# The row maxima of an attention group are split into three bfloat16 parts on GpSimd instead of VectorE

## The chip, the cores and the metric

The kernel runs on one core of a Trainium2 chip. The metric is the device time of one execution in microseconds (us). The core has a matrix engine (TensorE, PE in the profile, its weight loads PEld), three engines for everything else (VectorE or DVE, ScalarE or ACT, GpSimd or POOL), and a queue for DMAs (SyncE, SP). Each engine works through its own instructions in the order in which they are written; engines wait for each other by semaphores.

## The reference

A transformer block with modulation from a condition `L0_c`, over 4 batches of 1024 tokens with 256 features and 16 heads of 16:

```
h = layernorm(x) * (1 + ca) + sa
scores = Q K^T / sqrt(16);  probs = softmax(scores);  column 0 of probs is halved
x = x + ga * (probs V  Wo^T + bo)
h = layernorm(x) * (1 + cb) + sb
for each of the 4 batches, in order:         # the recurrence runs over axis 0
    f, i = sigmoid(h wf + c uf + bf), sigmoid(h wi + c ui + bi)
    c = f * c + i * tanh(h wc + c uc + bc)
x = x + gb * tanh(h wo + c_final uo + bo)
```

What matters here is the softmax: it needs the maximum of every row of scores (one row per query and head) before the exponentials.

## The kernel before

A batch is worked through in 64 steps: 8 groups of two heads, and in each group 8 tiles of 128 tokens (`hp, kt = divmod(i, KT)`). Every step does, on TensorE, in this order: four tiles of transposed scores (`exponents`, line 462), four tiles of plain scores for their maxima (`max_scores`, line 439), and the weighing of the values with the probabilities of two steps before (`weigh_values`, line 481). ScalarE takes the exponentials (line 697). VectorE takes the maximum of each plain tile (`maximum`, line 814). Plain scores have three banks, so TensorE can be at most three tiles ahead of VectorE. The plain scores run 13 steps (`LEAD`) ahead of the transposed ones.

The maximum does not come in as a bias. Since the transposed scores have the keys on the partitions, the negative maximum is added by the matmul itself, as three extra rows of the query operand. Its float32 value is split into three bfloat16 parts for that. Per group, around step `kt` = 3:

- `split_maxima` stage 0 (line 822): VectorE combines the half maxima of the group that is to come into `neg_max`, 128 x 16, ahead of the four maxima of step 3;
- stage 1, behind these maxima: high part (line 828) and rest (line 830); stage 2, at the start of step 4: middle part (line 834) and low part (line 836), which increments `max_split`;
- TensorE, at the end of step 4, waits for `max_split` and transposes the parts (`fill`, "maxT", line 545);
- ScalarE copies them out (`max_rows`, line 714), and two DMAs of SyncE (`place_maxima`, line 1365) put them into the ring of operands, `stack`; the first transposed scores of the next group wait for these DMAs (`max_loaded`).

Batches are interleaved: while batch b has its attention, the projections of batch b + 1 and all that follows the attention in batch b - 1 are spread over the steps, at places given by a plan (`ph.at`): "norm" (normalising a group's output), "oT", "wo", "hT", "qk", "v", "h2T", "gate", "pre". `first` is the phase of batch 0, `mid(b)` those of batches 1 and 2, `last` that of batch 3; `before` stands ahead of batch 0 and has one split of maxima of its own, written apart.

GpSimd's loop is `steps` (line 1262). For each step it does what the plan has for it: splitting a tile into a high and a low part for TensorE (`split`, lines 1153 and 1155; `split_half_tile`, lines 1162 and 1164), adding the residual (line 1242), and so on. In batch 0, at step 36 (`PREPARE_POST`, line 1267), it prepares all that batch 1 needs first: it splits eight weight matrices (`split_weights`, lines 1172 and 1174), fills the cell (line 1200) and limits the gates (`limit_gates`, lines 1210 to 1218, ending in `mod_ready`). It waits for its weights, for the first products with the cell's start value and for the rows of gates, all of them from the time ahead of batch 0.

The lines of batch 0's steps 35, 36 and 43 on GpSimd, and the maxima on VectorE, are those that the change touches.

Of the kernel before, what the change touches and what calls it, by code (L numbers as in the profile page):

```python
# [21 lines left out]
ALU = mybir.AluOpType  # L22
# [10 lines left out]
GROUPS = HEADS // 2  # L33
KT = L // P
# [187 lines left out]
def maxima_run(ph, i):  # L222

    return ph.qkv or i < STEPS - LEAD


def wait_past(eng, sem, value):

    if not isinstance(value, int) or value > 0:
        eng.wait_ge(sem, value)  # L230


def adaln_layer(nc, x, w_all, cols_in, rows_in, cT, wmod_in, pieces, x1_spill, pre_spill, out):
    ctx = ExitStack()
    with ctx:
        def sb(name, shape, dt=F32):
            return ctx.enter_context(nc.sbuf_tensor(name, shape, dt))[:]
# [4 lines left out]
        def sem(name):  # L242
            return ctx.enter_context(nc.semaphore(name))
# [28 lines left out]
        neg_max = sb("neg_max", [P, 2, TT])  # L272
        max_rest = sb("max_rest", [P, 2, TT])
        max_parts = sb("max_parts", [P, 2, 3, TT], BF16)
# [68 lines left out]
        max_seq = sem("max_seq")  # L343
        max_split = sem("max_split")
        max_loaded = sem("max_loaded")
# [43 lines left out]
        before, first, mid, last, after = phases()  # L389
# [415 lines left out]
        def _(dve):  # L805
# [11 lines left out]
            def split_maxima(ph, hp, stage):  # L817

                g = GROUPS * ph.b + hp + 1
                if stage == 0:  # L820
                    dve.wait_ge(scores_used, 32 * (g + 1))
                    v.tensor_reduce(neg_max[:, :, :], max_half[:, (hp + 1) % 2, :].rearrange(
                        "p (h q k) -> p h q k", h=2, k=2), AX.X, ALU.max, negate=True).then_inc(max_seq, 1)
                elif stage == 1:
                    dve.wait_ge(max_seq, 4 * g + 1)

                    wait_past(dve, max_loaded, 32 * g)
                    v.tensor_copy(max_parts[:, :, 0, :], neg_max[:, :, :]).then_inc(max_seq, 1)
                    dve.wait_ge(max_seq, 4 * g + 2)
                    v.tensor_tensor(max_rest[:, :, :], neg_max[:, :, :], max_parts[:, :, 0, :],  # L830
                                    ALU.subtract).then_inc(max_seq, 1)
                else:
                    dve.wait_ge(max_seq, 4 * g + 3)
                    v.tensor_copy(max_parts[:, :, 1, :], max_rest[:, :, :]).then_inc(max_seq, 1)
                    dve.wait_ge(max_seq, 4 * g + 4)
                    v.tensor_tensor(max_parts[:, :, 2, :], max_rest[:, :, :], max_parts[:, :, 1, :],
                                    ALU.subtract).then_inc(max_split, 1)

            def norm_stats(which, src, tiles):
                for n in tiles:  # L840
                    one = v.bn_stats(stats[:, which, n, :], src[:, n, :])
                if tiles[-1] % 4 == 3:
                    one.then_inc(stats_ready[which], 1)
# [159 lines left out]
            def steps(ph):  # L1003
                for i in range(STEPS):
                    hp, kt = divmod(i, KT)
                    of_next = ph.qkv or hp < GROUPS - 1
                    if kt == 3 and of_next:
                        split_maxima(ph, hp, 0)
                    if kt == 4 and of_next:
                        split_maxima(ph, hp, 2)  # L1010
                    if maxima_run(ph, i):
                        for n in range(4):
                            maximum(ph, i, n)
                    if kt == 3 and of_next:
                        split_maxima(ph, hp, 1)
                    if i in ph.at:
                        evacuate(ph, *ph.at[i])

                    if ph.qkv and i == 4:
                        dve.wait_ge(xn_in, 16 * (ph.b + 1))  # L1020
                    if ph.qkv and 4 <= i < 8:
                        norm_stats(0, xn, [2 * (i - 4), 2 * (i - 4) + 1])
                    if ph.qkv and i in (8, 9):
                        norm_moments(0, ph.b + 1, i - 8)
                    if ph.qkv and i in NORM1_APPLY:
                        norm_apply(0, ph.b + 1, xn, pair_of_tiles(i, NORM1_APPLY))

                    if ph.post and i in NORM2_STATS:
                        stats_after_attention(ph, NORM2_STATS.index(i))
                    if ph.post and i in NORM2_MOMENTS:  # L1030
                        norm_moments(1, ph.b - 1, NORM2_MOMENTS.index(i))
                    if ph.post and i in NORM2_APPLY:
                        if ph.qkv:
                            dve.wait_ge(act_read, ph.read("hT", 3))
                        norm_apply(1, ph.b - 1, x1, pair_of_tiles(i, NORM2_APPLY))
                    name, k = ph.at.get(i - 1, (None, 0))
                    if name == "gate" and k % 3 == 0:
                        keep_cell(ph, k // 3)
                    if name == "gate" and k % 3 == 2:
                        sum_gates(ph, k // 3)  # L1040
# [53 lines left out]
            for i in range(STEPS - LEAD, STEPS):  # L1094
                hp, kt = divmod(i + LEAD, KT)
# [48 lines left out]
        def _(pool):  # L1144
            g = nc.gpsimd
# [111 lines left out]
            def halve_cell(ph, th):  # L1257
                pool.wait_ge(gate_sum, 4 * (ph.b - 1) + 2 * th + 2)
                g.tensor_scalar(cell[:, :, th * HALF:(th + 1) * HALF], cell_sum[:, :, :], 0.5, 0.0, ALU.mult,  # L1259
                                ALU.add).then_inc(cell_ready, 1)  # L1260

            def steps(ph):
                for i in range(STEPS):
                    name, k = ph.at.get(i, (None, 0))
                    if ph.post and i == 1:
                        bias_residual(ph)
                    if not ph.post and i == PREPARE_POST:
                        pool.wait_ge(rest_in, 32)
                        pool.wait_ge(w_split, 2)
                        split_weights(1)  # L1270
                        pool.wait_ge(full, before.full("from_c0", GATES - 1))
                        split_weights(2)
                        start_cell()
                        limit_gates()
                    if name == "qk":
                        split(ph, k)
                    if name in FEATURES:
                        split_half_tile(ph, name, k)
                    if name == "wo":
                        add_residual(ph, k)  # L1280
                    if ph.qkv and i in (8, 9):
                        inverse_deviation(0, ph.b + 1, i - 8)
                    if ph.post and i in NORM2_MOMENTS:
                        inverse_deviation(1, ph.b - 1, NORM2_MOMENTS.index(i))
                    name, k = ph.at.get(i - 1, (None, 0))
                    if name == "gate" and k % 6 == 5:
                        advance_cell(ph, k // 6)
# [232 lines left out]
```

## Time and profile before

| | |
|---|---|
| three runs | 1100.76, 1110.22, 1111.13 us; median 1110.22 us |
| profiled execution | 1114.24 us, of which span 1112.4 us |
| busy: PE, DVE, ACT, POOL | 93%, 78%, 59%, 26% of the span |
| VectorE, maxima (line 814) | 643.7 us in 1024 instructions, 683 ns each |
| VectorE, idle ahead of line 814 | 150.6 us, 150.0 us of it released by TensorE's scores (line 439) |
| TensorE, idle ahead of line 439 | 30.9 us, 27.1 us of it released by VectorE's maxima (line 814) |

The profile is of one execution. Busy times overlap between engines. The granted clock is the TensorE clock that the chip allowed, as a share of full speed: 1.00 is 2.4 GHz and 0.50 is 1.2 GHz. Batch 0's steps begin at about 90 us, batch 1's at about 300, batch 2's at about 537, batch 3's at about 791 us.

### The profile page before, as it was taken

The numbers are of one execution on the slowest core, as the hardware profiler recorded it, in microseconds if no ns is written. First come the engines' busy times: TensorE is split into PE (matmuls) and PEld (weight loads), VectorE is DVE, ScalarE is ACT, GpSimd is POOL, SyncE is SP. The second block draws the span as 40 slices with busy tenths as digits, with TensorE's granted clock in tenths as the row PEclk, the third lists the DMA queues.
The fourth block names the chain that finished last, engine by engine and source line by source line (L and its number), as shares of the span: only waits on it lengthen the run. The fifth ranks groups of instructions, "written<-read, shape, count | busy, mean of one in ns | idle before, by whom it ended". The sixth has DMA issues, their size and how long they took to land.

```text
span 1112.4 us, 16601 instructions
## 1 busy us (share of the span) xinstructions
PE 1037.9 (93%) x5840; PEld 517.9 (47%) x5840; DVE 864.4 (78%) x1658; ACT 658.2 (59%) x1231; POOL 284.9 (26%) x280
## 2 busy tenths in 40 slices
PE   5999999999899999999899999999999999999892
PEld 4654344433344444444344454555344335554771
DVE  6468987888889888888889887686688997622668
ACT  3104687677765767767657767555576776566231
POOL 4110043980133441100433412010330002103424
PEclk9755999999989999999989999999799999999995
DMA  6823114121410241121412421011211110004303
GB/s 235 164 85 72 32 50 143 50 55 49 125 28 16 106 135 31 55 64 44 111 29 68 125 86 55 17 58 34 73 31 67 30 31 1 21 20 156 120 19 132
DMA packets 58147, 78.57 MB, mean 71 GB/s; under 512 B 20816, under 2 KB 39120, under 8 KB 57040
## 3 DMA queue, kind: packets, MB, share of 16 engines
q1 hardware_dynamic: 57872, 77.11, 23.1%
q8 instruction: 47, 0.77, 0.3%
q10 hardware_dynamic: 192, 0.39, 0.3%
q14 instruction: 36, 0.29, 0.1%
HBM read 44.97 MB, written 27.26 MB: 65 GB/s over the span
## 4 chain that ended last, share of the span: by engine, by line
PE 73%; DVE 21%; issue 2%; DMA 2%; ACT 0%; DVEq 0%; ACTq 0%; SPq 0%; POOL 0%
PE acc L481 18%; PE scoresT L462 15%; PE scores L439 13%; DVE max_half L814 13%; PE scoresT L496 5%; PE scoresT L498 4%; PE scoresT L497 4%; PE scoresT L506 2%; PE scoresT L515 2%; PE scoresT L508 2%; PE scoresT L507 2%; PE scoresT L542 1%; PE scores L496 1%; DVE xn L859 1%; PE scores L498 1%
## 5 line engine op out<-in xcount | busy, mean ns | idle before, releaser
L814 DVE TENSOR_REDUCE max_half<-scores 128x1 f32<-128x512 f32 x1024 | 643.7, 683 | 150.6 <-PE scores L439 150.0
L697 ACT ACTIVATE probs<-scoresT 128x512 f32<-128x512 f32 x1024 | 549.5, 598 | 219.9 <-PE scoresT L462 219.7
L439 PE MATMUL scores<-stack 48*128 48x512 f32 x1024 | 300.7, 445 | 30.9 <-DVE max_half L814 27.1
L481 PE MATMUL acc<-probs,v_now 128*32 128x512 f32 x2048 | 280.8, 621 | 0.4 <-ACT probs L697 0.4
L462 PE MATMUL scoresT<-stack 51*128 51x512 f32 x1024 | 268.3, 496 | 0.2 <-ACT probs L697 0.2
L462 PEld LDWEIGHTS scoresT<-stack 51*128 51x128 f32 x1024 | 104.3, 188 | 266.0 <-ACT probs L697 216.1
L439 PEld LDWEIGHTS scores<-stack 48*128 48x128 f32 x1024 | 148.3, 196 | 110.7 <-DVE max_half L814 99.2
L481 PEld LDWEIGHTS acc<-probs,v_now 128*32 128x32 f32 x2048 | 40.8, 109 | 77.8 <-issue 50.3
L496 PE MATMUL scoresT<-f_hi,w_hi 128*128 128x512 f32 x134 | 62.4, 466 | 4.2 <-DVE f_lo L884 4.2
L1162 POOL TENSOR_SCALAR f_hi<-whole 128x512 fp32r<-128x512 f32 x36 | 22.8, 633 | 169.3 <-ACT whole L730 120.2
L1259 POOL TENSOR_SCALAR cell<-cell_sum 128x1024 f32<-128x1024 f32 x6 | 6.3, 1047 | 197.5 <-DVE cell_sum L909 197.5
L498 PE MATMUL scoresT<-f_hi,w_lo 128*128 128x512 f32 x134 | 56.1, 419 | 0.0
L497 PE MATMUL scoresT<-f_lo,w_hi 128*128 128x512 f32 x134 | 55.9, 417 | 0.0
L758 ACT ACTIVATE gates<-scoresT,cols 128x512 f32<-128x512 f32 x24 | 16.5, 689 | 53.7 <-PE scoresT L498 53.7
L506 PE MATMUL scoresT<-w_hi,f_hi 128*128 128x256 f32 x160 | 48.2, 301 | 0.0
L1153 POOL TENSOR_SCALAR parts<-whole 128x512 fp32r<-128x512 f32 x28 | 17.4, 621 | 119.3 <-ACT whole L739 111.5
L1164 POOL TENSOR_TENSOR f_lo<-whole,f_hi 128x512 fp32r<-128x512 f32 x36 | 46.1, 1281 | 3.0
L739 ACT ACTIVATE whole<-scoresT,cols 128x512 f32<-128x512 f32 x31 | 21.3, 688 | 42.3 <-PE scoresT L498 42.3
L507 PE MATMUL scoresT<-w_lo,f_hi 128*128 128x256 f32 x160 | 44.5, 278 | 0.0
L508 PE MATMUL scoresT<-w_hi,f_lo 128*128 128x256 f32 x160 | 44.5, 278 | 0.0
L1225 POOL TENSOR_TENSOR rstd<-var_eps,minus_half 128x4 f32<-128x4 f32 x16 | 16.4, 1022 | 103.7 <-DVE var_eps L853 103.3
L496 PEld LDWEIGHTS scoresT<-f_hi,w_hi 128*128 128x128 f32 x134 | 27.0, 202 | 27.9 <-issue 19.8
(196 smaller groups left out, 1035.3 us busy)
## 6 DMA issues: line engine op xcount, KB each, us to landing
stack<-halves SPq DMA_DIRECT2D x378, 64.0 KB, 2.8
halves<-parts SPq DMA_DIRECT2D x32, 512.0 KB, 2.8
x<-in_x SPq DMA_DIRECT2D x4, 1024.0 KB, 7.0
xn<-in_x SPq DMA_DIRECT2D x3, 1024.0 KB, 5.6
x_spill<-x SPq DMA_DIRECT2D x3, 1024.0 KB, 4.4
pre_spill<-attn SPq DMA_DIRECT2D x12, 256.0 KB, 2.0
stack<-pre_spill SPq DMA_DIRECT2D x3, 1024.0 KB, 7.1
probs<-x_spill SPq DMA_DIRECT2D x12, 256.0 KB, 9.8
```

The lines of the kernel that those rows point to most:

```text
L439: mm(scores[m % BANKS][:, :], q_of(slot, h)[0:STACK, kt * P:(kt + 1) * P], k_of(slot, h)[0:STACK, kh * HALF:(kh + 1) * HALF], start=True, ...
L462: mm(take_turn(ph, 4 * i + n)[:, :], k_of(slot, h)[0:ROWS, kt * P:(kt + 1) * P], q_of(slot, h)[0:ROWS, qh * HALF:(qh + 1) * HALF], start=T ...
L481: one = mm(acc[j:j + 32, :], v_now[:, kt, head * VW:head * VW + 32], probs[:, step % (LAG + 1), h, qh * HALF:(qh + 1) * HALF], start=(kt = ...
L496: mm(dst, w1, hi[:, dt, :], start=begin, stop=False)
L497: mm(dst, w1, lo[:, dt, :], start=False, stop=False)
L498: one = mm(dst, w2, hi[:, dt, :], start=False, stop=end)
L506: mm(by_token(dst)[:, c, :], f_hi[:, dt, t], w_hi[:, u, dt, :], start=(dt == 0), stop=False)
L507: mm(by_token(dst)[:, c, :], f_hi[:, dt, t], w_lo[:, u, dt, :], start=False, stop=False)
L508: one = mm(by_token(dst)[:, c, :], f_lo[:, dt, t], w_hi[:, u, dt, :], start=False, stop=(dt == DT - 1))
L697: run(probs[:, step % (LAG + 1), h, qh * HALF:(qh + 1) * HALF], scoresT[ph.turn(m)[0]], ACT.Exp).then_inc(exp_done, 1)
L814: v.tensor_reduce(max_half[:, hp % 2, col:col + 1], scores[m % BANKS][:, :], AX.X, ALU.max).then_inc(scores_used, 1)
L1164: g.tensor_tensor(f_lo[:, dt, half], whole[:, k % 2, :], f_hi[:, dt, half].bitcast(F32), ALU.subtract).then_inc(split_features, 1)
```

## The change

The four instructions of a group behind the combining reduction are issued by GpSimd, at the top of step `kt` = 3 in its loop, ahead of what the plan has for that step. VectorE keeps the combining reduction, which now also waits for the previous group's split before it overwrites `neg_max`. The one split of `before` stays on VectorE, so 31 of 32 move.

```diff
@@ VectorE, split_maxima, stage 0
                     dve.wait_ge(scores_used, 32 * (g + 1))
+                    wait_past(dve, max_split, g)
                     v.tensor_reduce(neg_max[:, :, :], max_half[:, (hp + 1) % 2, :].rearrange(
@@ VectorE, steps
                     if kt == 3 and of_next:
                         split_maxima(ph, hp, 0)
-                    if kt == 4 and of_next:
-                        split_maxima(ph, hp, 2)
                     if maxima_run(ph, i):
                         for n in range(4):
                             maximum(ph, i, n)
-                    if kt == 3 and of_next:
-                        split_maxima(ph, hp, 1)
@@ GpSimd
+            def split_maxima(ph, hp):
+
+                g_done = GROUPS * ph.b + hp + 1
+                high, mid, low = (max_parts[:, :, n, :] for n in range(3))
+                pool.wait_ge(max_seq, 4 * g_done + 1)
+                wait_past(pool, max_loaded, 32 * g_done)
+                g.tensor_scalar(high, neg_max[:, :, :], 1.0, 0.0, ALU.mult, ALU.add).then_inc(max_seq, 1)
+                pool.wait_ge(max_seq, 4 * g_done + 2)
+                g.tensor_tensor(max_rest[:, :, :], neg_max[:, :, :], high, ALU.subtract).then_inc(max_seq, 1)
+                pool.wait_ge(max_seq, 4 * g_done + 3)
+                g.tensor_scalar(mid, max_rest[:, :, :], 1.0, 0.0, ALU.mult, ALU.add).then_inc(max_seq, 1)
+                pool.wait_ge(max_seq, 4 * g_done + 4)
+                g.tensor_tensor(low, max_rest[:, :, :], mid, ALU.subtract).then_inc(max_split, 1)
+
             def steps(ph):
                 for i in range(STEPS):
+                    if i % KT == 3 and (ph.qkv or i // KT < GROUPS - 1):
+                        split_maxima(ph, i // KT)
```

GpSimd before, in batch 0: the last query/key piece of step 29 (lines 1153, 1155) and behind it the preparation of step 36:

```order
L1153 TENSOR_SCALAR parts<-whole 128x512 [waits parts_out1,act_read]
L1155 TENSOR_TENSOR parts<-whole,parts 128x512 [waits split_seq]
L1172 TENSOR_SCALAR w_hi<-x 128x512 [waits w_split,rest_in]
L1174 TENSOR_TENSOR w_lo<-x,w_hi 128x512 [waits rest_rounded]
L1172 TENSOR_SCALAR w_hi<-x 128x512
```

The same place after the change (the line numbers are those of the changed kernel, in which GpSimd's lines up to the new function stand three lower):

```order
L1150 TENSOR_SCALAR parts<-whole 128x512 [waits parts_out1,act_read]
L1152 TENSOR_TENSOR parts<-whole,parts 128x512 [waits split_seq]
L1265 TENSOR_SCALAR max_parts<-neg_max 128x2x8 [waits max_loaded,max_seq]
L1267 TENSOR_TENSOR max_rest<-neg_max,max_parts 128x16 [waits max_seq]
L1269 TENSOR_SCALAR max_parts<-max_rest 128x2x8 [waits max_seq]
L1271 TENSOR_TENSOR max_parts<-max_rest,max_parts 128x2x8 [waits max_seq]
L1169 TENSOR_SCALAR w_hi<-x 128x512 [waits w_split,rest_in]
L1171 TENSOR_TENSOR w_lo<-x,w_hi 128x512 [waits rest_rounded]
```

The split of group 4 (step 35) has come in between the last piece and the preparation; the other end of the preparation is the last of eight rows of gates, behind which the split of group 5 (step 43) now stands:

```order
L1207 TENSOR_SCALAR ga_bo<-mod_rows 128x256 [waits gate_rows]
L1209 TENSOR_SCALAR ga_bo<-ga_bo 128x256 [waits gate_rows]
L1211 TENSOR_TENSOR mod_rows<-mod_rows,ga_bo 128x256 [waits gate_rows]
L1213 TENSOR_SCALAR mod_rows<-mod_rows 128x256 [waits gate_rows]
L1215 TENSOR_TENSOR mod_rows<-mod_rows,ga_bo 128x256 [waits gate_rows]
L1265 TENSOR_SCALAR max_parts<-neg_max 128x2x8 [waits gate_rows,max_loaded,max_seq]
```

Before, the first bias of batch 1 (line 1231) followed there directly.

VectorE before, around one group's split in batch 0 (the first three rows are "norm" of step 2):

```order
L922 RECIPROCAL inv_sum<-scoresT 128x16 [waits full]
L926 TENSOR_TENSOR o_tok<-scoresT,inv_sum 128x8x16 [waits sums_inverted]
L926 TENSOR_TENSOR o_tok<-scoresT,inv_sum 128x8x16
L822 TENSOR_REDUCE neg_max<-max_half 128x16 [waits scores_used]
L814 TENSOR_REDUCE max_half<-scores 128x1 [waits scores_full] x4
L828 CAST max_parts<-neg_max 128x2x8 [waits max_loaded,max_seq]
L830 TENSOR_TENSOR max_rest<-neg_max,max_parts 128x16 [waits max_seq]
L834 CAST max_parts<-max_rest 128x2x8 [waits max_seq]
L836 TENSOR_TENSOR max_parts<-max_rest,max_parts 128x2x8 [waits max_seq]
L814 TENSOR_REDUCE max_half<-scores 128x1 [waits scores_full] x28
```

The same after the change:

```order
L923 RECIPROCAL inv_sum<-scoresT 128x16 [waits full]
L927 TENSOR_TENSOR o_tok<-scoresT,inv_sum 128x8x16 [waits sums_inverted]
L927 TENSOR_TENSOR o_tok<-scoresT,inv_sum 128x8x16
L823 TENSOR_REDUCE neg_max<-max_half 128x16 [waits max_split,scores_used]
L814 TENSOR_REDUCE max_half<-scores 128x1 [waits scores_full] x32
```

The four instructions are gone from between the maxima, and the combining reduction has one wait more. The order of TensorE, of ScalarE and of SyncE's DMAs is the same as before.

## Rows read from the trace of the kernel before

**Rows 1.** The page, busy time, share of the span and instructions.

```profile
PE 1037.9 (93%) x5840; PEld 517.9 (47%) x5840; DVE 864.4 (78%) x1658; ACT 658.2 (59%) x1231; POOL 284.9 (26%) x280
```

**Rows 2.** The page, the chain that ended last, by engine.

```profile
PE 73%; DVE 21%; issue 2%; DMA 2%; ACT 0%; DVEq 0%; ACTq 0%; SPq 0%; POOL 0%
```

**Rows 3.** Groups by form, VectorE: count | busy us, mean ns | idle before.

```profile
L836 DVE TENSOR_TENSOR max_parts<-max_rest,max_parts 128x16 bf16<-128x16 f32 x32 | 10.9, 341 | 1.1
...
L834 DVE CAST max_parts<-max_rest 128x16 bf16<-128x16 f32 x32 | 7.1, 222 | 0.9
...
L830 DVE TENSOR_TENSOR max_rest<-neg_max,max_parts 128x16 f32<-128x16 f32 x32 | 6.8, 213 | 1.1
...
L828 DVE CAST max_parts<-neg_max 128x16 bf16<-128x16 f32 x32 | 5.7, 178 | 0.0
```

**Rows 4.** Groups by form, GpSimd.

```profile
L1164 POOL TENSOR_TENSOR f_lo<-whole,f_hi 128x512 fp32r<-128x512 f32 x36 | 46.1, 1281 | 3.0
...
L1162 POOL TENSOR_SCALAR f_hi<-whole 128x512 fp32r<-128x512 f32 x36 | 22.8, 633 | 169.3 <-ACT whole L730 120.2 <-ACT whole L727 49.1
...
L1214 POOL TENSOR_TENSOR mod_rows<-mod_rows,ga_bo 128x256 f32<-128x256 f32 x8 | 5.9, 738 | 0.7
```

**Rows 5.** Timeline, 549 to 553 us, batch 2: start us, us, instruction [idle before].

```profile
549.99 1.28 POOL L1164 TENSOR_TENSOR f_lo<-whole,f_hi 128x512 fp32r<-128x512 f32 x1
550.17 1.13 DVE L836 TENSOR_TENSOR max_parts<-max_rest,max_parts 128x16 bf16<-128x16 f32 x1
...
551.95 0.49 PE L439 MATMUL scores<-stack 48*128 48x512 f32 x1 [1.07 <-DVE max_half L814]
```

**Rows 6.** Windows of 14 us: length, busy us per engine, granted clock, DMA share, GB/s.

```profile
308.00:322.00 14.00, 12.95 (x71) 5.59 (x73) 12.83 (x27) 9.50 (x19) 2.54 (x4) 0.84 0.01 3
322.00:336.00 14.00, 13.55 (x84) 6.29 (x77) 12.00 (x25) 9.33 (x18) 7.36 (x7) 0.92 0.21 58
...
546.00:560.00 14.00, 12.93 (x66) 4.81 (x65) 12.16 (x27) 8.78 (x17) 3.11 (x4) 0.75 0.01 4
560.00:574.00 14.00, 13.55 (x84) 6.41 (x77) 11.58 (x24) 9.01 (x17) 6.79 (x7) 0.88 0.20 57
...
784.00:798.00 14.00, 12.52 (x62) 4.14 (x60) 10.03 (x16) 7.87 (x16) 9.06 (x8) 0.78 0.43 132
798.00:812.00 14.00, 14.00 (x60) 5.28 (x60) 8.93 (x20) 7.67 (x15) 2.75 (x3) 0.61 0.06 10
```

**Rows 7.** Timeline of GpSimd, 193 to 250 us, batch 0.

```profile
194.25 1.29 POOL L1155 TENSOR_TENSOR parts<-whole,parts 128x512 fp32r<-128x512 f32 x1
195.50 0.63 POOL L1172 TENSOR_SCALAR w_hi<-x 128x512 fp32r<-128x512 f32 x1
...
248.29 0.73 POOL L1218 TENSOR_TENSOR mod_rows<-mod_rows,ga_bo 128x256 f32<-128x256 f32 x1
```

**Rows 8.** Timeline of VectorE: combining reductions, groups 4 and 5 of batch 0, one of batch 3.

```profile
212.66 0.18 DVE L822 TENSOR_REDUCE neg_max<-max_half 128x16 f32<-128x32 f32 x1
...
237.10 0.18 DVE L822 TENSOR_REDUCE neg_max<-max_half 128x16 f32<-128x32 f32 x1
...
860.38 0.18 DVE L822 TENSOR_REDUCE neg_max<-max_half 128x16 f32<-128x32 f32 x1
```

**Rows 9.** Timeline of TensorE: values (line 481) in plain steps, transposes (line 545).

```profile
230.48 1.07 PE L481 MATMUL acc<-probs,v_now 128*32 128x512 f32 x8
233.43 1.07 PE L481 MATMUL acc<-probs,v_now 128*32 128x512 f32 x8
...
241.94 0.24 PE L545 MATMUL scoresT<-ident_bf,max_parts 128*48 128x128 bf16 x1
...
795.86 1.94 PE L481 MATMUL acc<-probs,v_now 128*32 128x512 f32 x8
800.44 1.93 PE L481 MATMUL acc<-probs,v_now 128*32 128x512 f32 x8
...
864.74 0.24 PE L545 MATMUL scoresT<-ident_bf,max_parts 128*48 128x128 bf16 x1
```

## The prediction

> **What bounds the kernel now.** I read the page first, then the groups of instructions by form, the timelines of single engines around the change, and the windows with the granted clock. The page says that TensorE is busy for 1037.9 us and VectorE for 864.4 us, GpSimd for only 284.9 us [rows 1]. The chain that ended last runs through TensorE for 73% and VectorE for 21% of the span [rows 2]. So TensorE sets the time, and VectorE sets it in some places: 21% of 1112.4 us are 234 us, or 27% of VectorE's 864.4 us of work. Removed VectorE work is therefore worth about a quarter of its length here, unless the place says otherwise. GpSimd is on the chain nowhere; what matters of it is when its results come, and its queue is in order.
>
> **What the change removes.** Of the four small VectorE instructions of a group, 32 each, the groups by form show 10.9 + 7.1 + 6.8 + 5.7 = 30.5 us [rows 3]. One of the 32 splits (that ahead of batch 0) stays, so 31/32, 29.6 us, leave VectorE. By the 27% above this is worth 8.0 us of the span; nothing and 29.6 us are the bounds. I take 10 us, a choice, because of what the collisions do. Lines 830 and 836 are the same subtraction on 128x16 elements, yet their means are 213 and 341 ns [rows 3], and one of the long ones is in [rows 5]: line 836 takes 1.13 us while GpSimd's two-input line 1164 runs for 1.28 us; both end at 551.3 us. TensorE, which needs the next maximum, then waits 1.07 us [rows 5]. Such a delayed split weighs more than its share.
>
> **What goes with these waits: the clock.** Such a wait stands in batch 1 and again in batch 2, and in the windows of both the granted clock leaves 1.00: 0.84 and 0.92 in the two windows from 308 us, 0.75 and 0.88 in the two from 546 us [rows 6]. The levels are 2.4 and 1.2 GHz (1.00 and 0.50), so a window of 14 us with mean m holds 28 x (1 - m) us at the lower level: 4.5 + 2.2 = 6.7 us and 7.0 + 3.4 = 10.4 us. What such time costs I take from the step that does nothing but attention: from one weighing of values to the next it takes 233.43 - 230.48 = 2.95 us at the full clock and 800.44 - 795.86 = 4.58 us at the half [rows 9], a loss of 1 - 2.95/4.58 = 36%. So the two stretches cost 2.4 and 3.7 us. If the split no longer makes TensorE wait there, the clock stays up, and 6.1 us come back; the bound on the other side is 0, where the clock falls for another reason.
>
> **What the change adds.** Four GpSimd instructions on 128x16 elements in each of 31 groups, each waiting for the one before. The trace has none so small. The two-input rows take 738 ns at 256 and 1281 ns at 512 elements [rows 4], a straight line that gives 229 ns at 16, an estimate; the one-input row is below the two-input row of its size (633 against 1281 ns at 512 [rows 4]). I take 1.2 us for the four with their hand-overs. The bounds are VectorE's cheapest of the four, 178 ns, four times (0.7 us) [rows 3], and the whole 512-element prices, 2 x 0.633 + 2 x 1.281 = 3.8 us [rows 4]. TensorE asks for the result when it transposes the parts (line 545). From the start of the combining reduction (line 822) to that transpose the shortest of the 31 distances is 864.74 - 860.38 = 4.36 us [rows 8, 9]; less the 0.95 us that VectorE saves in between, and the reduction's 0.18 us, 3.2 us remain. So 1.2 us are hidden behind the maxima of the next steps, if GpSimd is free. The new VectorE wait (for the previous group's split) costs nothing: that split lies a whole group back. Behind it are queued the maxima, for which TensorE's scores wait.
>
> **Where GpSimd is not free.** Its queue now holds the split of group 4 of batch 0 ahead of the preparation for batch 1 (weights, cell, gates), and the split of group 5 behind it, as the order in the part on the change shows. Before, the preparation began at 195.50 us, right after the last query/key piece, and ended at 248.29 + 0.73 = 249.02 us: 53.5 us without a gap [rows 7]. Now it can't begin before the reduction of group 4, at 212.66 us [rows 8], is over and split: 212.66 + 0.18 + 1.2 = 214.0 us. It ends at 267.6 us, and the split of group 5 at 268.8 us. TensorE reached the transpose of group 5 at 241.94 us [rows 9]; all that follows in its queue stands behind it. So TensorE stands still for 268.8 - 241.9 = 26.8 us. With the bounds of the chain it is 25.8 to 32.1 us. Nothing hides this: VectorE can go on only until its three score banks are used up, and ScalarE has no scores. VectorE's savings in groups 4 and 5 don't shorten it, since it is counted from the reduction of group 4. Late next are the copy of the rows and their DMAs, but they have three steps, some 9 us, before the keys are asked for.
>
> After the standstill TensorE begins at the lower clock: in [rows 5, 6] it fell after a wait of 1.07 us. The steps there are the plain ones; the three low stretches that I read lasted 6.7, 10.4 and, in the windows from 784 us, 6.2 + 10.9 = 17.1 us [rows 6]. Between the last two the loss is 3.7 to 6.1 us; I take 5.
>
> The Trainium skill ("TensorE: Matmul & The Clock Gate", Terms) puts the penalty at the throttled time times 1 - K/N, a half at 1.2 GHz. By that the same stretches would cost 5.2 to 8.6 us and the sum would be some 2 us higher. The step's own rows, 36%, are lower, since part of a step waits for other engines, and I go by them.
>
> **The sum**, against the profiled execution's 1114.24 us: + 26.8 (standstill) + 5 (clock after it) - 10 (VectorE's work) - 6.1 (clock in batches 1 and 2) = 1129.9 us. The median of the three runs, 1110.22 us, is 4.0 us below the profiled execution; I take half of that off and say 1128 us.
>
> **The rivals.**
> - GpSimd's four instructions cost what their 512-element sisters do, 3.8 us. Then they outlast the 3.2 us, and TensorE waits some 0.6 us in each of 30 groups, 18 us more: 1148 us. For it: no row shows so small an operation. Against it: the price falls with the size in [rows 4]. The Trainium skill ("GPSIMD Engine Reference", Engine selection) speaks against such a move, elementwise work belonging on VectorE, with GpSimd about twice as slow for two inputs; by twice line 830's 213 ns the four would take 1.2 us, which stays hidden.
> - Not slower: VectorE's work was on the path almost everywhere. Then 29.6 less the two groups inside the standstill, 27.7 us, and the 6.1 us of clock stand against 31.8 us, and the sum is 1112 us. It decides from 25.7 us of relief on. For it: VectorE is busy for 78%, and TensorE needs its maxima to free the banks. Against it: the 27% of [rows 1, 2].
> - The standstill does not come, because GpSimd has the preparation behind it by then: 1114.24 - 16.1 = 1098 us. It would need the preparation to run before the split of group 4, which the queue excludes, or to be far shorter than its 53.5 us.
>
> **Chances.** Forecast 0.70, expensive GpSimd 0.08, full relief 0.18, no standstill 0.04. The range takes in the forecast's own spread (1121 to 1140 us, from the bounds of the standstill and half to one and a half times the relief) and reaches down to the full relief: 1113 to 1140 us. About 1% is what a measurement of this kernel can tell from no change, 1099 to 1121 us. Slower by more: the forecast and the expensive GpSimd less the forecast's lower end, 0.73. Faster: no standstill, 0.04. The same: 0.23.
>
> **What would show it.** In the profile of the changed kernel GpSimd should be idle from the last query/key piece to the split of group 4, then busy for 53.5 us in one piece; TensorE should show one idle stretch of about 27 us ahead of a transpose of line 545, released by GpSimd, and low clock for 10 to 17 us after it. VectorE should have 124 instructions fewer and GpSimd as many more, each new one near 0.2 us. Windows over the first steps of batches 1 and 2 should stay at 1.00. The forecast is wrong if the standstill is under 20 us, if other groups' transposes wait for GpSimd too, or if the stretches outside the standstill shorten by over 25 us.

## The result, and the profile after

| | median us | lowest to highest | runs |
|---|---|---|---|
| kernel before | 1105.49 | 1099.82 to 1111.13 | 4 |
| changed kernel | 1126.01 | 1124.50 to 1128.17 | 4 |

The changed kernel takes 1.0205 times as long, 95% interval 1.0153 to 1.0258: slower, by 1.5% to 2.6%. (A ratio here compares undisturbed executions only, so it need not be the quotient of two medians.) The profiled execution took 1124.73 us, of which span 1122.9 us, against 1114.24 and 1112.4 us before.

The page of the changed kernel, busy time and the chain that ended last, against [rows 1, 2]:

```profile
PE 1026.2 (91%) x5840; PEld 512.1 (46%) x5840; DVE 838.8 (75%) x1534; ACT 655.3 (58%) x1231; POOL 310.1 (28%) x404
PE 76%; DVE 15%; POOL 5%; issue 2%; DMA 1%; ACT 0%; DVEq 0%; SPq 0%; POOLq 0%; ACTq 0%
```

VectorE has 124 instructions and 25.6 us less, GpSimd 124 instructions and 25.2 us more. GpSimd, at 0% of the chain before, now holds 5% of it: 52 us, of which 51 us lie in one place. The groups by form show that this is not the price of the four instructions (against [rows 3]):

```profile
L1267 POOL TENSOR_TENSOR max_rest<-neg_max,max_parts 128x16 f32<-128x16 f32 x31 | 6.7, 217 | 2.6
L1271 POOL TENSOR_TENSOR max_parts<-max_rest,max_parts 128x16 bf16<-128x16 f32 x31 | 6.7, 217 | 2.6
L1269 POOL TENSOR_SCALAR max_parts<-max_rest 128x16 bf16<-128x16 f32 x31 | 6.3, 204 | 2.7
L1265 POOL TENSOR_SCALAR max_parts<-neg_max 128x16 bf16<-128x16 f32 x31 | 6.3, 204 | 323.3 <-DVE neg_max L823 323.0 <-POOL mod_rows L1215 0.3
```

Each is near 0.2 us. The place is the preparation. GpSimd's timeline in batch 0, the split of group 4 and the first piece behind it, then the last row of gates and the split of group 5 (against [rows 7]):

```profile
201.59 0.20 POOL L1265 TENSOR_SCALAR max_parts<-neg_max 128x16 bf16<-128x16 f32 x1 [17.39 <-DVE neg_max L823]
...
202.65 0.62 POOL L1169 TENSOR_SCALAR w_hi<-x 128x512 fp32r<-128x512 f32 x1
...
255.01 0.72 POOL L1215 TENSOR_TENSOR mod_rows<-mod_rows,ga_bo 128x256 f32<-128x256 f32 x1
255.99 0.20 POOL L1265 TENSOR_SCALAR max_parts<-neg_max 128x16 bf16<-128x16 f32 x1 [0.26 <-POOL mod_rows L1215]
...
256.87 0.22 POOL L1271 TENSOR_TENSOR max_parts<-max_rest,max_parts 128x16 bf16<-128x16 f32 x1
```

GpSimd stood idle for 17.39 us, until VectorE's reduction of group 4; then it prepared for 53.1 us, and only then split group 5, whose maxima VectorE had combined at 225.10 us. The timeline of TensorE (against [rows 9]):

```profile
228.89 0.39 PE L439 MATMUL scores<-stack 48*128 48x512 f32 x2
257.23 0.27 PE L545 MATMUL scoresT<-ident_bf,max_parts 128*48 128x128 bf16 x1 [27.95 <-POOL max_parts L1271]
...
258.58 1.93 PE L481 MATMUL acc<-probs,v_now 128*32 128x512 f32 x8
263.17 1.93 PE L481 MATMUL acc<-probs,v_now 128*32 128x512 f32 x8
...
286.73 1.93 PE L481 MATMUL acc<-probs,v_now 128*32 128x512 f32 x8
291.02 1.07 PE L481 MATMUL acc<-probs,v_now 128*32 128x512 f32 x8
```

TensorE stands still for 27.95 us, and the next seven weighings of values come at the lower clock, 4.58 us apart or more. The list of waits of TensorE shows that no other transpose waited for GpSimd:

```profile
PE scoresT L545 <- POOL max_parts L1271: 28.0, 1, 28.0
PE scores L439 <- DVE max_half L814: 22.6, 57, 1.1
```

The windows of 14 us (columns as in [rows 6]) show the standstill, the low clock behind it, and then the first steps of batches 1, 2 and 3:

```profile
238.00:252.00 14.00, 0.00 (x0) 0.00 (x0) 0.00 (x0) 0.00 (x0) 12.64 (x17) 0.50 0.00 0
252.00:266.00 14.00, 8.77 (x33) 3.28 (x35) 3.77 (x6) 3.49 (x8) 4.24 (x9) 0.50 0.01 2
266.00:280.00 14.00, 14.00 (x52) 5.10 (x49) 7.45 (x12) 7.02 (x14) 0.00 (x0) 0.50 0.21 56
280.00:294.00 14.00, 13.81 (x63) 5.03 (x61) 9.50 (x19) 7.37 (x16) 0.84 (x4) 0.64 0.07 11
...
336.00:350.00 14.00, 14.00 (x91) 6.00 (x89) 13.55 (x29) 11.07 (x23) 6.06 (x10) 1.00 0.01 3
560.00:574.00 14.00, 13.37 (x85) 5.23 (x83) 12.61 (x25) 11.39 (x23) 8.45 (x11) 1.00 0.24 49
798.00:812.00 14.00, 12.54 (x60) 4.15 (x60) 10.03 (x16) 7.93 (x15) 8.84 (x8) 0.76 0.43 132
```

While TensorE stands, GpSimd alone is busy, at 12.64 of 14 us. By the last of the low windows (28 x 0.36 = 10.1 us) the clock is back at about 290 us, 33 us after the transpose.

**Where the time went**, by distances between the same instructions in the two profiled executions:

| stretch | before, us | after, us | difference | predicted |
|---|---|---|---|---|
| start to the first transpose of maxima | 86.22 | 76.85 | -9.4 | 0 |
| reduction of group 4 to transpose of group 5 | 29.28 | 55.91 | +26.6 | +26.8 |
| transpose of group 5 to that of group 7 | 47.89 | 59.22 | +11.3 | +5 |
| all the rest | 949.0 | 930.9 | -18.1 | -16.1 |
| span | 1112.4 | 1122.9 | +10.5 | +15.7 |

The first row has nothing to do with the change: around the start of batch 0 the lower clock lasts 61 us before and 34 us after, 42 and 19 us of them ahead of the first transpose, and these 23 us by the 36% of the prediction are 8.3 of the 9.4 us. That this is chance is shown by a further execution of the kernel before (below): there the first transpose comes at 78.26 us, with 20 us at the lower clock ahead of it. The same price splits the fourth row. In it lie the other 20 and 15 us of that start, and in the first steps of batches 1, 2 and 3 the lower clock lasts 6.8 + 10.2 + 17.1 = 34.1 us before and 13.7 us after. Together that is 25 us less, or 9.0 us; the other 9.1 us are VectorE's relief itself.

### The profile page after: what moved, and what is told of

Read it like the earlier page. It is cut to its first block, busy times and chain, and to the rows that moved or that the text cites. A ratio compares the mean times of both kernels' runs of the same rounds, so it can differ in the third digit from the quotient of the medians.

```text
span 1122.9 us, 16632 instructions
## 1 busy us (share of the span) xinstructions
PE 1026.2 (91%) x5840; PEld 512.1 (46%) x5840; DVE 838.8 (75%) x1534; ACT 655.3 (58%) x1231; POOL 310.1 (28%) x404
## 4 chain that ended last, share of the span: by engine, by line
PE 76%; DVE 15%; POOL 5%; issue 2%; DMA 1%; ACT 0%; DVEq 0%; SPq 0%; POOLq 0%; ACTq 0%
PE acc L481 19%; PE scoresT L462 16%; PE scores L439 13%; DVE max_half L814 9%; PE scoresT L496 5%; PE scoresT L498 4%; PE scoresT L497 4%; PE scoresT L506 2%; PE scoresT L515 2%; PE scoresT L508 2%; PE scoresT L507 2%; PE scoresT L542 1%; PE scores L496 1%; POOL w_lo L1171 1%; DVE xn L860 1%
## 5 line engine op out<-in xcount | busy, mean ns | idle before, releaser
L439 PE MATMUL scores<-stack 48*128 48x512 f32 x1024 | 292.2, 442 | 25.3 <-DVE max_half L814 22.6
L462 PE MATMUL scoresT<-stack 51*128 51x512 f32 x1024 | 274.7, 499 | 0.2 <-ACT probs L697 0.2
L462 PEld LDWEIGHTS scoresT<-stack 51*128 51x128 f32 x1024 | 106.7, 189 | 271.2 <-ACT probs L697 217.4
L439 PEld LDWEIGHTS scores<-stack 48*128 48x128 f32 x1024 | 145.6, 196 | 94.9 <-DVE max_half L814 84.1
L1265 POOL TENSOR_SCALAR max_parts<-neg_max 128x16 bf16<-128x16 f32 x31 | 6.3, 204 | 323.3 <-DVE neg_max L823 323.0
L758 ACT ACTIVATE gates<-scoresT,cols 128x512 f32<-128x512 f32 x24 | 16.5, 688 | 53.7 <-PE scoresT L498 53.7
L1152 POOL TENSOR_TENSOR parts<-whole,parts 128x512 fp32r<-128x512 f32 x28 | 35.9, 1282 | 2.3
```

The lines of the kernel that those rows point to most:

```text
L439: mm(scores[m % BANKS][:, :], q_of(slot, h)[0:STACK, kt * P:(kt + 1) * P], k_of(slot, h)[0:STACK, kh * HALF:(kh + 1) * HALF], start=True, ...
L462: mm(take_turn(ph, 4 * i + n)[:, :], k_of(slot, h)[0:ROWS, kt * P:(kt + 1) * P], q_of(slot, h)[0:ROWS, qh * HALF:(qh + 1) * HALF], start=T ...
```

## The experiments

The theory: one thing makes it slower, the preparation that stands between the splits of groups 4 and 5; the other 29 splits are a gain, through VectorE. The first rival: GpSimd's new work or its waits cost time in every group. The second: VectorE's relief is worth next to nothing, or nearly all of its length.

**The preparation in three parts.** The order stays, but the rows of gates move to steps 44 and 52 of batch 0, behind the splits of groups 5 and 6.

```diff
-            def limit_gates():
+            def limit_gates(ns):
-                for n in range(2):
+                for n in ns:
-                g.sem_inc(mod_ready, 1)
+                if 1 in ns:
+                    g.sem_inc(mod_ready, 1)
                         start_cell()
-                        limit_gates()
+                    if not ph.post and i == PREPARE_POST + KT:
+                        limit_gates([0])
+                    if not ph.post and i == PREPARE_POST + 2 * KT:
+                        limit_gates([1])
```

> All 31 splits stay on GpSimd, but the preparation for batch 1 is cut in three: weights and cell at step 36 (about 18 us), four rows of gates at step 44 and four at step 52 (about 17.5 us each), each between two splits. Standstill theory: what made the change slow is only the split of group 5 standing behind 53.5 us of preparation. Then TensorE waits for GpSimd at no transpose of line 545, the 28 us standstill and the low clock behind it (33 us at 1.2 GHz, 11 to 12 us lost) are gone, and the relief stays: the stretches of the two traces outside the standstill differ by 2.0 + 1.5 + 5.5 + 7.3 + 1.8 = 18 us, so 16 to 19 us faster than before, a ratio of about 0.984. Rival, the hand-overs to GpSimd cost in every group: not faster than before, ratio 1.00 or above.

Measured: 1085.06 us (1080.66 to 1087.85, 6 runs) against 1107.82 us for the kernel before on the same chip (17 runs), ratio 0.980, interval 0.9744 to 0.9855: faster than both kernels, and by 22.8 us a little more than the 16 to 19 us expected (the part below with the clock taken out says why). All 31 splits are on GpSimd. The timelines of GpSimd at the same place, and of TensorE at the transpose that had waited:

```profile
206.63 0.21 POOL L1266 TENSOR_SCALAR max_parts<-neg_max 128x16 bf16<-128x16 f32 x1 [17.38 <-DVE neg_max L823]
...
230.40 0.20 POOL L1266 TENSOR_SCALAR max_parts<-neg_max 128x16 bf16<-128x16 f32 x1 [4.85 <-DVE neg_max L823]
```

```profile
234.25 0.24 PE L545 MATMUL scoresT<-ident_bf,max_parts 128*48 128x128 bf16 x1
```

The split of group 5 now follows VectorE's reduction, and GpSimd waits for it, not the other way round. TensorE's transpose has no wait. GpSimd's work is the same, so the first rival falls: what costs is the place of the preparation.

**The same, and VectorE does the four instructions as well**, on scratch that nothing reads (`rest_again`, `parts_again`), at their old places. Against the run before, this measures the relief alone.

```diff
+            def split_again(ph, hp, stage):
...
                     if kt == 3 and of_next:
                         split_maxima(ph, hp, 0)
+                    if kt == 4 and of_next:
+                        split_again(ph, hp, 2)
...
+                    if kt == 3 and of_next:
+                        split_again(ph, hp, 1)
```

> As e1_spread, but VectorE also does the four instructions again, on scratch that nobody reads, at the places where it did them before the change. If the relief is VectorE's time between the maxima (and the clock that its collisions with GpSimd cost), it is lost again: about 18 us slower than e1_spread and as fast as the kernel before, ratio 0.99 to 1.005. If the relief came from something else (the earlier result, the new order on GpSimd), e6 is as fast as e1_spread, ratio 0.984.

Measured: 1110.41 us (1108.21 to 1130.54, 12 runs), 25.4 us above the run before it, on the same chip, where 18 us were expected; against the kernel before 1.0058 (1.0019 to 1.0096). The groups by form of VectorE show what was added:

```profile
L857 DVE TENSOR_TENSOR parts_again<-rest_again,parts_again 128x16 bf16<-128x16 f32 x31 | 13.4, 432 | 1.1
L851 DVE TENSOR_TENSOR rest_again<-neg_max,parts_again 128x16 f32<-128x16 f32 x31 | 7.2, 231 | 1.1
...
L855 DVE CAST parts_again<-rest_again 128x16 bf16<-128x16 f32 x31 | 6.6, 212 | 0.9
L849 DVE CAST parts_again<-neg_max 128x16 bf16<-128x16 f32 x31 | 5.8, 188 | 0.0
```

33.0 us of VectorE's work cost 25.4 us of time, which looks as if nearly all of it were on the path. The windows say otherwise. From batch 0 to batch 3's first steps the lower clock lasts 34 us here and 3 us in the run before it, around the start of batch 0 55 and 48 us. These 38 us at 36% are 13.7 us, and some 12 us remain as direct relief: 35% of the 33.0 us, near the 9.1 us above. One of the falls is this one, in batch 0 (the first row), where the run without the repeat stays at full clock (the second):

```profile
222.00:236.00 14.00, 13.98 (x59) 5.47 (x55) 7.91 (x13) 7.39 (x15) 5.25 (x6) 0.60 0.21 57
```

```profile
222.00:236.00 14.00, 13.27 (x84) 5.21 (x81) 12.23 (x23) 10.68 (x22) 8.29 (x14) 1.00 0.29 89
```

Ahead of it, in the timeline of all engines, the repeated low part is held beside an instruction of GpSimd, and TensorE waits 1.78 us for the maxima behind it:

```profile
212.36 1.28 POOL L1195 TENSOR_TENSOR w_lo<-x,w_hi 128x512 fp32r<-128x512 f32 x1
212.54 1.13 DVE L857 TENSOR_TENSOR parts_again<-rest_again,parts_again 128x16 bf16<-128x16 f32 x1
...
214.33 0.49 PE L442 MATMUL scores<-stack 48*128 48x512 f32 x1 [1.78 <-DVE max_half L817]
```

**All groups but 4 and 5 of batch 0**, and then **only these two**: one function decides which engine splits; the second kernel has `in` for `not in`.

```diff
+def by_pool(ph, hp):
+    return (ph.b, hp) not in ((0, 4), (0, 5))
...
+                    if kt == 4 and of_next and not by_pool(ph, hp):
+                        split_maxima(ph, hp, 2)
...
-                    if i % KT == 3 and (ph.qkv or i // KT < GROUPS - 1):
+                    if i % KT == 3 and (ph.qkv or i // KT < GROUPS - 1) and by_pool(ph, i // KT):
```

> The change without groups 4 and 5 of batch 0: these two splits are again on VectorE, the other 29 on GpSimd. GpSimd has nothing that holds the preparation, so it starts right behind the last query/key piece, at about 185 us, as before. Standstill theory: no standstill, and nearly the whole relief: 15 to 18 us faster than before, ratio 0.984 to 0.987. If the time was lost by GpSimd in all groups: slower than before by at least 1%.

> Only groups 4 and 5 of batch 0 move to GpSimd, the other 29 splits stay on VectorE as before. Standstill theory: all of the loss and hardly any relief: + 26.6 us (standstill) + 11 us (low clock behind it) - 1 us, 35 to 38 us slower than before, ratio 1.032 to 1.035. Rival, every move costs the same small amount: 2 of 31 parts of the loss, ratio below 1.005.

Measured: without the two groups 1095.34 us (1088.26 to 1100.23, 4 runs) against 1107.82 us, ratio 0.9895 (0.9818 to 0.9973); TensorE's transposes wait nowhere for GpSimd. Only the two: 1136.92 us (1133.17 to 1151.52, 4 runs) against 1110.29 us, ratio 1.0314 (1.0217 to 1.041). The timeline of TensorE in the second:

```profile
256.61 0.27 PE L550 MATMUL scoresT<-ident_bf,max_parts 128*48 128x128 bf16 x1 [28.11 <-POOL max_parts L1280]
...
257.96 1.93 PE L486 MATMUL acc<-probs,v_now 128*32 128x512 f32 x8
...
262.25 1.06 PE L486 MATMUL acc<-probs,v_now 128*32 128x512 f32 x8
```

Two of 31 moved splits make the whole loss, with the same standstill; the other 29 gain 1%. Both effects are smaller than expected: 12.5 us of gain for 15 to 18 us, and 26.6 us of loss for 35 to 38 us. Behind this standstill only one weighing came at the lower clock, against seven.

**A shorter and a longer preparation.** The first kernel limits only the first of the two sets of gates; it leaves out the second, which the result needs, and serves for timing alone. The second kernel adds four more rows of five instructions behind `mod_ready`, into `ga_bo`.

```diff
-                for n in range(2):
+                for n in range(1):
```

```diff
                 g.sem_inc(mod_ready, 1)
+                for b in range(BATCH):
+                    sign, done = ga_bo, 5 * (2 * BATCH + b)
+                    source = mod_rows[:, 1, b, :]
+                    g.tensor_scalar(sign, source, 0.0, 2.0, ALU.is_ge, ALU.mult).then_inc(gate_rows, 1)
...
```

> The change, with the second half of the limiting of gates left out (the rows of the second gate stay as they were), so the preparation is 17.5 us shorter. Standstill theory: the standstill falls from 28 to about 10.5 us, and the time by at least 17.5 us against the changed kernel, to about 1108 us. On the clock: if the low stretch behind it depends on what runs after the standstill (the plain steps), it is again about 33 us long and nothing more is saved; if it depends on the length of the standstill, it is shorter and the time falls by up to 28 us.

> The changed kernel with four more rows of five instructions (128x256) at the end of the preparation, into a tile that nothing reads: 17.5 us more of GpSimd's work ahead of the split of group 5, nothing else changed. If the standstill is set by the length of what stands between the splits of groups 4 and 5, TensorE's idle stretch ahead of the transpose of group 5 grows from 28.0 to 45.5 us and the time by 17.5 us against the changed kernel of this call (more or less by up to 10 us, for the low clock behind the standstill has lasted from 4.6 to 33 us). If something else makes TensorE stand, the stretch stays near 28 us and the time too.

Measured: the shorter one 1099.90 us (1091.36 to 1117.30, 10 runs) against 1110.29 us, ratio 0.995 (0.9901 to 0.9999); it is 8 us under the 1108 us expected, and the changed kernel was not run on that chip. The longer one 1144.51 us (1129.08 to 1156.89, 4 runs) against 1107.42 us, ratio 1.0235 (1.0112 to 1.0357), and 18.3 us above the changed kernel of the same chip. The transpose of group 5 in each:

```profile
238.51 0.27 PE L545 MATMUL scoresT<-ident_bf,max_parts 128*48 128x128 bf16 x1 [10.40 <-POOL max_parts L1271]
```

```profile
283.97 0.27 PE L545 MATMUL scoresT<-ident_bf,max_parts 128*48 128x128 bf16 x1 [45.53 <-POOL max_parts L1284]
```

17.6 us out make 17.55 us less standstill, 17.5 us in make 17.58 us more: us for us, as work in order does.

**Only the first group of batches 1 and 2**, the two where the trace of before shows a delayed split and a falling clock: the function above with `(ph.b, hp) in ((1, 0), (2, 0))`.

> Only group 0 of batches 1 and 2 moves to GpSimd (the two places where a collision of line 836 with GpSimd's two-input split was followed by the lower clock); all else as before. If the collisions caused the two falls of the clock: no fall in the first ten steps of batches 1 and 2, 6 us of clock and about 1 us at each collision, 6 to 9 us faster than before, ratio 0.992 to 0.995. If the clock falls there for another reason: at most 2 us faster, ratio 0.998 to 1.000.

Measured: 1100.34 us (1090.62 to 1104.31, 12 runs) against 1110.29 us (23 runs), ratio 0.9936 (0.9898 to 0.9974). Two splits of 31, some 4 us of VectorE's work even where they are held up (0.17 + 0.57 + 0.17 + 1.13 us in the one of [rows 5]), bring 0.3% to 1%, or 3 to 11 us, which takes in the 6 to 9 us expected. In its profile the two places have no such wait and no fall: the windows from 270 to 330 us and from 505 to 560 us, with the first ten steps of batches 1 and 2, are at 1.00. How much of the gain is clock is told below.

**Both kernels again.** The kernel before once more, for the clock of one more execution; the changed kernel twice more, on two chips.

> The kernel before, one more look. Between the two traces the stretch ahead of the first combining reduction of batch 0, where the two kernels have the same instructions on every engine but for waits, differs by 9.4 us, and the clock is low from 44 us in the one and from 61 us in the other. If that is chance, the trace of this run shows its own length of low clock in that stretch, and its time follows it. If it comes from the change, this trace again has it low from 44 us on.

> The changed kernel, one more look at the clock behind its standstill. In its first trace the clock is low for 33 us after the standstill, in that of the run with only groups 4 and 5 moved for 4.6 us after one of the same length. If the length is chance, this trace shows a third one, and its time moves with it by about a third of the difference; if the 33 us belong to the changed kernel, it shows them again.

> The changed kernel, unaltered, for comparison on this chip. By the sum of the terms read from the two profiles (standstill +27, clock behind it +2 to +11, VectorE's relief -12 to -14, clock in batches 1 and 2 -3 to -6) it is 4 to 23 us slower than the kernel before, 0.4% to 2%, according to how long the low clock lasts in both; the standstill itself is 28 us in every execution.

| | median us | runs | before there | ratio, interval |
|---|---|---|---|---|
| before, one look | 1111.17 | 1 | 1107.82 | |
| changed, second time | 1121.06 | 8 | 1116.03 | 1.0073, 1.0018 to 1.0128 |
| changed, third time | 1126.21 | 10 | 1107.42 | 1.0137, 1.0086 to 1.0188 |

The standstill is 28.15 and 27.95 us in the two profiles of the changed kernel. What varies is the clock. Behind the standstill five weighings were slow in the second execution and one in the third. The first steps of batch 2 were at full clock in the first and the second execution, but not in the third; this is its window there:

```profile
545.00:559.00 14.00, 12.31 (x57) 4.22 (x57) 9.93 (x17) 7.87 (x16) 10.11 (x8) 0.76 0.74 199
```

No split of VectorE is left there. TensorE waits even so, for the maxima behind two additions of gates on VectorE. The timelines of TensorE and VectorE in that third execution:

```profile
549.16 0.50 PE L439 MATMUL scores<-stack 48*128 48x512 f32 x2 [1.06 <-DVE max_half L814]
```

```profile
545.30 0.68 DVE L907 SCALAR_TENSOR_TENSOR gates<-gates 128x512 f32<-128x512 f32 x1
546.02 0.69 DVE L910 TENSOR_TENSOR cell_sum<-gates 128x512 f32<-128x512 f32 x1
```

The same wait of 1.06 us stands at that place in the kernel before (at 536.68 us, with no fall) and in its repeat (at 539.18 us, with a fall of 3.4 us; there the delayed split, with its wait of 1.05 us at 555.99 us, made none). So a short wait of TensorE is followed by a fall only sometimes. The lower clock in the first steps of batches 1 and 2 lasted 17.0 and 6.8 us in two executions of before, and 0, 0, 6.8 and 17.1 us in four with the change (the kernel with the longer preparation is the fourth).

The twelve profiles together tell more of these waits. Between 140 and 1000 us TensorE waits 37 times for 1.0 to 1.8 us for VectorE's maxima. Behind 10 of the 13 that follow a low part held beside GpSimd the clock falls within 2.3 us; behind the 12 at the start of batch 2 it does so in 5; behind the 12 at the start of batch 1 (1.14 or 1.15 us) never. A delayed split is thus not the only wait that a fall follows, but the one that it follows most often.

**All executions with the clock taken out.** The executions of the experiments have their span s and their mean granted clock m on record, so that 2 x (1 - m) x s is the time at the lower clock. In the 46 of the kernel before that the ratios use, this time is 72 to 134 us, and the spans follow it on a straight line, 0.35 us for each us, with a scatter of 1.4 us: the prediction's 36%, now from whole executions. The table takes 0.36 us off the span for each us at the lower clock outside the standstill (the share within it is that of the profiles); what is left is an estimate of the span at full clock.

| kernel | executions | mean us at the lower clock | of it in the standstill | span less 0.36 x the rest | against before |
|---|---|---|---|---|---|
| before | 46 | 102.7 | 0 | 1067.9 | |
| changed, three times | 19 | 128.9 | 25.3 | 1084.3 | +16.4 |
| preparation in three parts | 6 | 75.1 | 0 | 1055.7 | -12.2 |
| the same, four instructions again | 11 | 108.3 | 0 | 1069.9 | +2.0 |
| without groups 4 and 5 | 4 | 96.8 | 0 | 1058.1 | -9.8 |
| only groups 4 and 5 | 3 | 136.1 | 26.3 | 1094.3 | +26.4 |
| shorter preparation | 8 | 92.5 | 7.5 | 1066.3 | -1.6 |
| longer preparation | 3 | 141.2 | 41.8 | 1101.7 | +33.8 |
| only the first groups | 12 | 92.2 | 0 | 1064.5 | -3.4 |

With the clock taken out the pieces agree: the two splits cost 26.4 us, about the 26.6 us that the standstill adds between the same instructions; 17.6 us of preparation less or more move the time by 18.0 and 17.4 us; the relief of VectorE is 12.2 us when it is taken and 14.2 us when the work is put back. The two first groups alone are worth 3.4 of some 4 us of work, much more than a split's average share. What the kernel with three parts gained beyond 12.2 us is clock: 67 to 85 us at the lower one in all its executions, and 100 to 129 us with the four instructions put back. So their return does bring the lower clock back; but 7 of the 46 executions of before lie under 85 us too, so chance has its part.

## Why the prediction came out as it did

It forecast 1128 us, and 1126.01 us were measured; the three measurements of the changed kernel, 5.0 to 20.5 us above their kernels of before, stand around the forecast's 15.7 us. That the median came within 2 us is luck, for the clock alone moves both kernels by more. Two of its terms held, two were mis-sized, one influence was missing.

- **The bound and the place: held.** GpSimd waited for group 4, prepared in one piece, and split group 5 last. The order of the instructions and three times of the trace were enough: when the reduction of group 4 comes, how long the preparation is, and when TensorE asks.
- **The standstill, 26.8 us: held.** 27.95 us in the profile, +26.6 us between the same instructions. The two kernels with another length of the preparation move it us for us.
- **GpSimd's price: held.** Four instructions of 0.20 to 0.22 us, 1.1 us from 255.99 to the end of the last at 257.09 us, against 1.2 us taken; no other transpose waits. The time free for them was misread: the shortest of the 31 distances from reduction to transpose is not 4.36 us but that of the last split, 978.98 - 974.95 = 4.03 us, which leaves 2.9 us and not 3.2 us. It changed nothing, as 1.1 us fit into both. The expensive GpSimd was no danger. The Trainium skill ("GPSIMD Engine Reference", Engine selection) has GpSimd about twice as slow for two inputs; here line 1267 takes 217 ns and VectorE's line 830 took 213 ns on average [rows 3], collisions included, so at 16 elements the trace doesn't agree, and the measurement decides.
- **VectorE's relief, 10 us: held in size.** 9.1 us between the two profiles, some 12 us with the four instructions put back, and 12.2 and 14.2 us over all executions with the clock taken out. That is a third to two fifths of the moved work, not all of it, so the rival of full relief falls too: its 27.7 us would need the clock to be counted as work.
- **The clock behind the standstill, 5 us: the step that failed in size.** It took 10 to 17 us at the lower clock, from other stretches. Here the stretch lasted 33 us and cost 11.3 us. The Trainium skill ("TensorE: Matmul & The Clock Gate", Terms) would make that a half, 16.5 us; the trace shows 34%, and the line through 46 executions 35%. By that rule both terms of the clock would grow, this one from 5 to 6.9 us and that in batches 1 and 2 from 6.1 to 8.6 us (estimates), so the prediction's "some 2 us higher" left one of them out; the sum would hardly have moved. In the other executions with a standstill the slow weighings behind it are five and one (28 us), one (28.11 us), two (10.40 us) and two (45.53 us). At 4.58 - 2.95 = 1.63 us each [rows 9] the cost is 1.6 to 11.4 us, and it doesn't follow the length of the standstill.
- **The clock in batches 1 and 2, 6.1 us: right in the first profile, wrong as a rule.** The windows are at 1.00, as forecast. But the step ascribed the falls to the delayed splits alone, and the repeats show another wait of 1.06 us there that remains and can do the same. In the four profiles with the first groups' splits (or their repeat) on VectorE the lower clock in these two batches lasts 17.0, 6.8, 23.9 and 6.8 us, 13.6 us on average; in the eight others it lasts 0 to 17.1 us, 5.1 us on average. The 8.5 us between them are 3 us of time, half of the term.
- **Missing: the clock around the start of batch 0.** Its low stretch lasts between 31 and 75 us in the twelve profiles, whatever the kernel. The kernel before itself has 61 and 75 us. At 36% this is a spread of 16 us, as much as the whole effect. The clock is why the kernel before has medians up to 1116.03 us: on that chip its executions spent 122 us at the lower clock on average, on three others 97 to 102 us, and with the clock taken out the four agree within 1.3 us. Where in those executions it was low, only the profiles could tell. The start is also why one pair of profiles shows +10.5 us where the other terms give 26.6 + 11.3 - (18.1 - 1.7) = 21.5 us.

What stays open: what decides, after the same wait on the same instructions, whether the clock falls and for how long it stays down. No run here tells that, and the share of the delayed splits in the falls rests on 13 such waits in five profiles.

## What to carry to other kernels

Before small, urgent work goes to an engine that is idle for three quarters of the time, look at what stands ahead of and behind each piece in that engine's queue: a share of idle time says nothing of one uninterrupted block of 53 us. If there is such a block, cut it between the urgent pieces before giving the move up: the same move, with the preparation in three parts, is 2% faster instead of 1% to 2% slower (1.1% of it with the clock taken out). And compare two profiles stretch by stretch with the granted clock beside it, or chance in one stretch passes for an effect of the change.

## What the runs showed of the hardware

- After standstills of 28 us, on the same instructions, the lower clock lasted from one slow step (about 5 us) to seven (33 us). After one of 45.53 us it lasted two.
- Small VectorE instructions were held beside instructions of GpSimd. Line 857 of the run with the four instructions put back, with two inputs in SBUF, takes 174 to 176 ns in the 19 of 31 places where GpSimd runs nothing beside it; beside a two-input instruction of GpSimd it takes up to 1276 ns, and the seven that are over 1 us end 30 to 36 ns behind that instruction. Casts with one input were held too, line 855 for up to 577 ns and one of line 849 for 870 ns. The reduction of scores, which reads PSUM, takes 685 ns against 683 before, though GpSimd has more to do. The two-input case agrees with the Trainium skill ("GPSIMD Engine Reference", Specifications), by which the two engines share their SBUF interfaces and contend where VectorE's instruction has two SBUF inputs or runs in a 2-port perf mode. Whether the casts run in such a mode no run here shows.
- Over 46 executions of the kernel before, each us at the lower clock (1.2 instead of 2.4 GHz) cost 0.35 us of time, in a mix of matmuls and waits for other engines.
- GpSimd does an instruction on 128x16 elements in 204 ns with one input and 217 ns with two, where the straight line through its larger rows gave 229 ns.
